# One core, a gated attention and feed-forward layer: the place of one buffer, the order of the fourth transpose, and the bank that x's rows pass through

## The edit

The features' buffer `hidden` (and `probs_odd`, which shares its place) is reserved first in SBUF and no longer last. In an early step the fourth group of probabilities is transposed after the scores of the next sequence. Tiles 0 and 1 of x (of the first four) pass through the projection's bank in steps 2 and 3, and ScalarE copies them behind the copies of probabilities; before, they passed through a feed-forward bank in steps 3 and 4, and were copied ahead of the queries. One copy of probabilities, group 3 of sequence 6, goes from ScalarE to VectorE.

```diff
 def copied_by_act(s):
-    return (0, 1, 2, 3) if s < EARLY + 2 else (0, 2)
+    return (0, 1, 2, 3) if s < EARLY + 1 else (0, 1, 2) if s < EARLY + 2 else (0, 2)
...
+        with nc.sbuf_tensor("probs_odd", [P, HEADS * P], FP32) as probs_odd:
+            pass
+        hidden = sb("hidden", [P, FC, TOKENS], FP32R)
         with nc.sbuf_tensor("w_raw", [P, FC, 2 * D], FP32) as w_raw:
             pass
...
-        with nc.sbuf_tensor("probs_odd", [P, HEADS * P], FP32) as probs_odd:
-            pass
-        hidden = sb("hidden", [P, FC, TOKENS], FP32R)
...
         def x_bank(j):
-            return ps_x[j % 2 if j >= TILES else 3 if j == TILES - 2 else 2]
+            return ps_x[j % 2 if j >= TILES else (1, 1, 3, 2)[j]]
...
             for s in range(EARLY):                       # ScalarE
                 exponentials(s, (0, 1, 2, 3))
-                if s >= 3:
-                    copy_x(s - 3)
                 copy_queries(s + 1)
                 for g in (0, 1, 3):
                     copy_probs(s, g)
+                if 2 <= s < TILES:
+                    copy_x(s - 2)
...
                         bank = ps_early[g]               # transpose_probs
                         pe.wait_ge(exped, HEADS * s + (g + 1) * PER_GROUP)
-                        if g == 0:
-                            after(pe, x_copied, s - 2)
...
                 after(pe, residual_added, s)             # project
+                if s < TILES:
+                    after(pe, x_copied, s - 1)
...
                 elif x_bank(j) is ps_x[2]:               # transpose_x
-                    pe.wait_ge(probs_copied[3], s if j < 2 else s + 1)
-                else:
+                    pe.wait_ge(probs_copied[3], s + 1)
+                elif x_bank(j) is ps_x[3]:
...
                     apply_values(s - 1)                  # TensorE's early loop
-                    if s >= 3:
-                        transpose_x(s - 3, s)
                     project(s - 1)
                 transpose_qk(s + 1)
-                transpose_probs(s, range(GROUPS))
+                transpose_probs(s, (0, 1, 2))
                 scores(s + 1)
+                transpose_probs(s, (3,))
+                if 2 <= s < TILES:
+                    transpose_x(s - 2, s)
```

## The program it belongs to

```python
x = x + tanh(g_xattn[0]) * xattn(layernorm(x), ctx, ctx, ...)   # per sequence, q and k are RMS-normed and rotated, causal softmax, then w_out
x = x + tanh(g_ffn[0]) * ffn(layernorm(x), W0, bias0, W1, bias1)
# ffn: X = fp16(x); D = fp16(gelu(X @ W0.T + bias0)) (2048 features); E = fp16(D @ W1.T + bias1)
```

## The kernel as it stood

| | |
|---|---|
| median of 3 runs | 412.02 us (411.95 to 414.34) |
| the profiled execution | 410.93 us, span 409.1 us |
| TensorE (PE) busy | 393.6 us, 96% of the span |
| VectorE (DVE) busy | 243.9 us, 60% |
| ScalarE (ACT) busy | 217.1 us, 53% |
| GpSimd (POOL) busy | 167.2 us, 41% |
| chain of waits, by engine | PE 63%, ACT 21%, DVE 6%, issue 4%, POOL 3%, DMA 2% |

### Profiler output for the unedited kernel

How to read it: one execution, slowest core, us unless ns; L and a number is a source line. 1 busy time by engine, 2 the same in 40 slices (tenths; PEclk the granted TensorE clock), 3 DMA queues, 4 the chain that set the end, 5 groups by cost and what they waited for, 6 DMA issues and landing times.

```text
span 409.1 us, 7303 instructions
## 1 busy us (share of the span) xinstructions
PE 393.6 (96%) x2388; PEld 283.5 (69%) x2388; DVE 243.9 (60%) x944; ACT 217.1 (53%) x669; POOL 167.2 (41%) x174
## 2 busy tenths in 40 slices
PE   8889988999989999999999999999999999999995
PEld 3645556685867768586776868577676857888884
DVE  5889998598898682847656373766636322222121
ACT  1688887879494353948564261947656201332000
POOL 4698967366945270724545171543604000000000
PEclk9999999999999999999999999999999999999998
DMA  6997211269460302475440200355450100882001
GB/s 180 342 299 284 106 52 54 75 240 351 134 233 0 117 1 86 135 224 187 159 151 14 75 32 26 130 186 179 160 197 0 53 0 26 273 293 79 26 26 51
DMA packets 28212, 53.52 MB, mean 131 GB/s; under 512 B 3088, under 2 KB 13456, under 8 KB 28048
## 3 DMA queue, kind: packets, MB, share of 16 engines
q1 hardware_dynamic: 27456, 52.97, 38.9%
q10 hardware_dynamic: 720, 0.10, 0.2%
HBM read 40.48 MB, written 12.58 MB: 130 GB/s over the span
## 4 chain that ended last, share of the span: by engine, by line
PE 63%; ACT 21%; DVE 6%; issue 4%; POOL 3%; DMA 2%; SPq 0%; ACTq 0%; POOLq 0%; DVEq 0%
PE bank L1011 29%; PE bank L991 18%; ACT probs L495 8%; PE bank L882 5%; PE bank L946 5%; ACT probs_odd L495 3%; ACT L529 3%; ACT probs L492 3%; PE bank L900 2%; PE bank L928 1%; ACT hidden L525 1%; DVE hidden L731 1%; DMA w_raw<-in_w_t 1%; DVE w_split L708 1%; POOL probs L393 1%
## 5 line engine op out<-in xcount | busy, mean ns | idle before, releaser
L1011 PE MATMUL bank<-w_split,hidden 128*128 128x512 f32 x512 | 129.3, 405 | 0.0
L1011 PEld LDWEIGHTS bank<-w_split,hidden 128*128 128x128 f32 x512 | 94.5, 188 | 28.7 <-issue 8.1
L991 PE MATMUL bank<-x_t,w_ring 128*128 128x512 f32 x384 | 93.2, 398 | 0.3
L991 PEld LDWEIGHTS bank<-x_t,w_ring 128*128 128x128 f32 x384 | 71.2, 188 | 21.6 <-issue 5.3
L525 ACT ACTIVATE hidden<-bank,bias 128x512 f16<-128x512 f32 x64 | 43.9, 686 | 60.4 <-PE bank L991 55.6
L495 ACT ACTIVATE probs<-probs,minus_max 128x128 f32<-128x128 f32 x176 | 68.0, 388 | 14.3 <-DVE minus_max L625 14.3
L731 DVE CAST hidden<-hidden 128x512 fp32r<-128x512 f16 x64 | 33.8, 534 | 53.8 <-ACT hidden L525 53.8
L946 PE MATMUL bank<-w_out,mixed_t 128*128 128x512 f32 x128 | 58.5, 599 | 2.2 <-DVE mixed_t L675 1.8
L381 POOL TENSOR_TENSOR qk_cos<-qk_normed,rope_cos 128x640 f32<-128x640 f32 x15 | 23.6, 1572 | 88.2 <-DVE qk_normed L614 88.2
L393 POOL TENSOR_TENSOR probs<-probs,inv_sum 128x512 f32<-128x512 f32 x44 | 47.6, 1102 | 25.9 <-DVE inv_sum L649 25.8
L625 DVE CUSTOM_DVE_ANT_0 probs<-bank,causal 128x128 f32<-128x128 f32 x224 | 49.2, 285 | 8.9 <-PE bank L900 8.9
(11 more groups left out here) (81 smaller groups left out, 454.2 us busy)
## 6 DMA issues: line engine op xcount, KB each, us to landing
w_ring<-w_split_out SPq DMA_DIRECT2D x48, 512.0 KB, 4.2
w_raw<-in_w_t SPq DMA_DIRECT2D x32, 256.0 KB, 5.1
w_split_out<-w_split SPq DMA_DIRECT2D x16, 512.0 KB, 4.9
x_ring<-in_x SPq DMA_DIRECT2D x16, 256.0 KB, 3.2
out<-x_ring SPq DMA_DIRECT2D x16, 256.0 KB, 2.0
ctx_ring<-in_ctx SPq DMA_DIRECT2D x16, 64.0 KB, 3.7
w_out<-in_w_out_t SPq DMA_DIRECT2D x1, 1024.0 KB, 7.4
norm_w<-in_q_norm_w SPq DMA_DIRECT2D x1, 256.0 KB, 3.3
```

What stands on the lines that cost most here:

```text
L991: last = nc.tensor.matmul(ps_ffn[f % 2][:, :], halves[:, cols], x_t[:, k, :], start=(k == 0 and half == 0), stop=(k == KC - 1 and half == 1))
L1011: last = nc.tensor.matmul(ps_ffn[t % 2][:, :], hidden[:, f, t * P:(t + 1) * P], w_split[:, f, half * D:(half + 1) * D], start=(f == 0 and ...
```

## On the chip

New time over old: 0.9921, so faster.

The changed kernel takes 409.04 us (median of 14 runs, 407.67 to 410.69) against 411.54 us of the kernel before (14 runs); the ratio is 0.9921, 95% interval [0.9903, 0.9939]. By the ratio that is 3.3 us less (0.0079 x 411.54); the medians alone lie 2.5 us apart. An execution with a mean granted clock of TensorE of 0.993 to 0.996 took some 1.5 to 3 us longer than one of the same kernel at 0.998 or more (six of the 14 of the changed kernel, 409.59 to 410.69 us against 407.67 to 409.16), and their share differs from kernel to kernel, so the traces tell more than a median. The span of the profiled executions falls from 409.1 to 406.2 us.

A forecast was written before the change was run, and what follows sets the result against it. TensorE was taken as the bound from 70 us on, so gains lay in the five attention steps before: 0.44 to 0.74 us and 0.3 us, about 1.0 us in all, with the buffer's move at zero; forecast 411.0 us, 409.3 to 412.5.

The forecast's parts named there:

- the move of the buffer: Features' buffer placed elsewhere in SBUF: changes addresses only, no row prices it, put at zero with some spread.
- The early steps: Five attention steps before the first feed-forward product: about 1.0 us saved in all, passed on to the end.
- step 3: Early attention step of 11.01 us, mask to mask: shrinks by 0.44 us if VectorE's order stays packed, at most 0.74.
- step 2: Early attention step of 10.27 us, mask to mask: the length step 3 might come down to; itself to gain little.
- Step 4: Early attention step ending with normalisation of x's last rows, which also waits for VectorE and GpSimd: credited 0.3 us.
- Step 0, step 1: Early attention step: the fourth bank alone was to give it little, since TensorE isn't alone on the ring of engines.
- The way to slower: ScalarE's copy of x, now last before the exponentials, delays them and the projection, twice 0.5 us: 413.0 us; slower 0.03.

## Afterwards

### Why the prediction was too cautious

**The main cause of the outcome.** In the kernel before, the second feed-forward product read its stationary rows (the features) and its moving rows (the weights) from SBUF places whose distance was not a multiple of 512 bytes, and where its matmuls run back to back they started 234.3 ns apart instead of 226.7. The change moved the features' buffer, and the distance became a multiple of 512 by it. With the move alone the ratio is 0.9943 [0.9912, 0.9973]; with nothing but 160 unused bytes ahead of the buffer, so that the distance came right at the old end of SBUF, 0.9928 [0.99, 0.9956]. In the two traces TensorE is busy with the second product for 129.3 us before and 127.0 after, 2.3 us less, out of 2.96 us of span.

**The step that failed.** The prediction set the move of the buffer at zero: "changes addresses only; no row prices it". There was a row for it. From the page before (busy us, mean ns; idle us before it), the second product and three of the four token groups of the first, same shape, same type, hardly any wait:

```profile
L1011 PE MATMUL bank<-w_split,hidden 128*128 128x512 f32 x512 | 129.3, 405 | 0.0
L991 PE MATMUL bank<-x_t,w_ring 128*128 128x512 f32 x384 | 93.2, 398 | 0.3
```

The 252.5 and 242.7 ns of busy time for each matmul that follow from it were a sign that the second product had something to gain, though not a measure: after the change it still has 248.1 (127.0 us for 512). The steps of the last token group are the measure, and they stood in the trace of the kernel before: 234.3 ns in the second product and 227.0 in the first. The second product reads the buffer that was moved, on the engine that is busy for 96% of the span. With 2.3 us more taken off, the forecast of 411.0 us would have been 408.7, near the 409.04 measured.

**The early steps: the sum was right, partly by luck, the shares were not.** Predicted was 1.0 us from the five attention steps ahead of the first feed-forward product. With the new order alone, the buffer left at its old place, the ratio is 0.9976 [0.9952, 0.9999], 1.0 us. From one step's first mask to the next one's in the traces, step 3 went from 11.01 to 10.25 us; 0.76 us, where 0.44 to 0.74 was given: without the copy of x's rows ahead of the queries it is as long as step 2. Step 4, credited with 0.3 us, gave nothing: from its first mask to the next sequence's it takes 12.12 and 12.11 us, since VectorE's and GpSimd's chain to the last rows of x was its end by both. Step 0, credited with little, got 0.63 us shorter (9.66 to 9.03): VectorE has no residual to add there yet, and the mask had waited for the scores (0.54 us) and the scores for the fourth transpose; step 1 gave 0.23 us of it back (10.26 to 10.49). Why it did was not followed further. So it was an unforeseen 0.40 us that stood in for step 4's 0.3. The five steps together are 1.17 us shorter; the first product starts only 0.8 us earlier, because the first mask of all came 0.37 us later in the trace after (14.82 against 14.45 us). The steps repeat to 0.02 us in the other traces with the same order.

**The way to slower didn't happen.** The prediction's rival was that ScalarE's copy of x, now last, holds up the exponentials and the projection, twice 0.5 us. In step 3 that copy began at 54.70 us and the first exponential of the next step at 55.17, 0.32 us behind the start of its mask, where it was 0.33 before (55.64 to 55.97). The chain of waits passes through that copy, but it delayed nothing that can be seen. The waits that the trace shows for the projection are for VectorE's product, none for that copy.

**Two read ports.** The Trainium skill, "SBUF — State Buffer", gives under "A bandwidth-pool intuition that's wrong (but worth ruling out)" TensorE's moving operand a read port and adds a "2nd independent read port for LDWEIGHTS" (the weight loads). By that alone the place of the two operands to each other would not matter. The runs differ: with the features moved by 32 bytes against the weights, the step goes from 226.7 to 233.3 ns, and the measurement decides.

**What stays open.** The rests tried by 512 are 0 (fast) and 32, 352, 384 (232.4 to 234.3 ns), that is 32, 160 and 128 bytes off the nearest multiple; whether a rest of 256 is fast was not run, so that a multiple of 256 may do, nor was it looked into what in the chip collides. The runs moved the features against every other buffer of the kernel at once. That it is the distance to the weights that counts is argued: in the last token group these two are all that TensorE reads, and of the 29 us from 375 to 404 in the trace before VectorE was busy for 4.8, ScalarE for 0.6 and GpSimd for none, while the step stayed at 234 ns. The gains of the move alone (2.3 us) and of the order alone (1.0 us) add up to the 3.3 us of the whole change; the 160 bytes alone gave 3.0, with an interval of 1.8 to 4.1.

### What to carry to other kernels

Where two matmul groups of one shape and type run back to back without waits at unlike steps, compare the SBUF addresses of their operands before looking for a dependency. In this kernel stationary and moving rows at a distance of a multiple of 512 bytes ran at 226.7 ns a step and others at 232 to 234. A pad of 160 bytes ahead of one buffer mended it here, and so did putting that large buffer first, ahead of small ones whose sizes shift what follows. And when a change "only" moves buffers, look for the rows that could show what it moves before calling it free.

### What the runs showed of the hardware

The step of back-to-back matmuls of this shape went with the distance of their two operands in SBUF: 226.7 ns at 32768 and 176128 bytes, 234.3 at 175968, 232.4 at 176000, 233.3 at 32800. Moving both by 32 bytes left it at 226.7 ns.

A wait of TensorE can cost more than its length. In the profiled execution of the kernel with the move alone (411.02 us), TensorE did nearly nothing between 116 and 118 us (it waited 2.0 us for a copy of probabilities), and its granted clock fell to 0.50, the 1.2 GHz level, behind it. From its windows (window, length, TensorE, weight loads, VectorE, ScalarE, GpSimd busy, granted clock, DMA share, GB/s):

```profile
112.00:116.00 4.00, 4.00 (x29) 3.40 (x27) 4.00 (x7) 2.78 (x7) 1.71 (x2) 1.00 0.79 250
116.00:118.00 2.00, 0.09 (x1) 0.00 (x0) 2.00 (x4) 2.00 (x6) 0.00 (x0) 1.00 0.92 299
118.00:120.00 2.00, 1.88 (x36) 1.22 (x40) 1.18 (x8) 1.98 (x3) 1.18 (x1) 0.76 0.92 367
120.00:122.00 2.00, 2.00 (x10) 0.70 (x3) 2.00 (x16) 1.99 (x10) 2.00 (x3) 0.50 0.08 31
```

In the profiled execution of the changed kernel the wait at that place was 0.7 us, and the clock stayed at 1.00:

```profile
116.00:118.00 2.00, 2.00 (x38) 1.00 (x31) 2.00 (x12) 1.97 (x4) 0.77 (x1) 1.00 1.00 399
118.00:122.00 4.00, 4.00 (x14) 2.37 (x13) 4.00 (x27) 4.00 (x19) 3.92 (x4) 1.00 0.06 22
```

The Trainium skill, "TensorE: Matmul & The Clock Gate", Part 1, has the same two levels, 1.2 and 2.4 GHz, and a clock that follows how busy TensorE has been; the rows above agree, with 1.00 up to the wait and 0.50 behind it. Of the kernel with the move alone, three of ten executions had a mean clock of 0.996 and took 411.02 to 411.81 us, the others 408.20 to 410.16. The copy that the scores wait for there is among those that the change spreads over two engines (one of four goes to VectorE), but this was not run by itself, and it doesn't rule such a fall out: six of the 14 executions of the changed kernel had a mean clock of 0.994 to 0.996, with no trace that shows where.
